# Routing a chunk of tokens inside the biased attention over the next chunk's queries

**Profiler page.** The page is one execution under the profiler, slowest core; times in us unless marked ns, Lnnn a source line. Parts: engine busy times, 40 slices in busy tenths (PEclk is TensorE's granted clock), DMA queues, the critical chain, the costliest instruction groups (busy, mean ns, idle before and its releaser), DMA issues. The chain is left out here.

```text
span 5586.9 us, 110518 instructions
## 1 busy us (share of the span) xinstructions
PE 4787.9 (86%) x39176; PEld 2470.6 (44%) x39176; DVE 4232.6 (76%) x5227; ACT 3090.2 (55%) x5303; POOL 922.4 (17%) x914
## 2 busy tenths in 40 slices
PE   6589999999999999999984336836899987999998
PEld 3233333333333333333333225623556654666666
DVE  4589999999999999999926452346766455887787
ACT  1058888888888888888871111201222224555554
POOL 0000000000000000000005651054331002444443
PEclk8689999999999999999986668968999987999999
DMA  5322332232232222222212005742211012111010
GB/s 184 115 92 90 102 102 99 89 102 97 89 98 83 82 76 83 79 78 81 69 46 67 25 5 177 235 125 73 60 58 32 1 70 71 28 28 28 24 28 20
DMA packets 241233, 431.75 MB, mean 77 GB/s; under 512 B 37545, under 2 KB 142010, under 8 KB 238608
## 3 DMA queue, kind: packets, MB, share of 16 engines
q1 hardware_dynamic: 197024, 355.05, 20.2%
q0 software_dynamic: 26928, 62.99, 3.5%
q10 hardware_dynamic: 16896, 8.39, 0.7%
HBM read 329.23 MB, written 133.89 MB: 83 GB/s over the span
## 5 line engine op out<-in xcount | busy, mean ns | idle before, releaser
L579 DVE TENSOR_REDUCE attn_mpart<-attn_ps_max 128x2 f32<-128x1024 f32 x2048 | 2497.8, 1225 | 119.6 <-PE attn_ps_max L617 111.3
L524 ACT ACTIVATE attn_probs<-attn_ps_exp 128x512 f32<-128x512 f32 x4096 | 2220.7, 595 | 352.4 <-PE attn_ps_exp L633 107.7
L617 PE MATMUL attn_ps_max<-attn_keys,attn_quer 54*128 54x512 f32 x4096 | 1504.8, 461 | 81.2 <-DMA attn_keys<-k_laid 54.1
L633 PE MATMUL attn_ps_exp<-attn_quer,attn_keys 54*128 54x512 f32 x4096 | 1504.8, 450 | 22.4 <-issue 13.6
L648 PE MATMUL attn_ps_out<-attn_probs,attn_vals 128*32 128x256 f32 x16384 | 1320.9, 394 | 8.1 <-ACT attn_o_sb L530 7.5
L633 PEld LDWEIGHTS attn_ps_exp<-attn_quer,attn_keys 54*128 54x128 f32 x4096 | 616.5, 186 | 878.4 <-ACT attn_probs L524 840.0
L617 PEld LDWEIGHTS attn_ps_max<-attn_keys,attn_quer 54*128 54x128 f32 x4096 | 604.5, 190 | 122.4 <-DVE attn_mpart L579 63.5
L648 PEld LDWEIGHTS attn_ps_out<-attn_probs,attn_vals 128*32 128x32 f32 x16384 | 324.4, 108 | 753.1 <-issue 399.5
L1324 POOL DMA_INDIRECT ra_rows<-y_rows,slots x256 | 254.2, 993 | 359.5 <-DVE ra_total L1491 288.1
L1395 PE MATMUL ra_psO<-ra_vals,ra_probT 128*128 128x256 f32 x1152 | 278.5, 388 | 32.9 <-DVE ra_probT L1569 25.7
L808 POOL DMA_INDIRECT x_rows<-disp_pay,slots x256 | 258.6, 1010 | 205.5 <-DVE slots L955 124.1
(11 more groups left out here) (312 smaller groups left out, 5497.5 us busy)
## 6 DMA issues: line engine op xcount, KB each, us to landing
attn_keys<-k_laid SPq DMA_DIRECT2D x256, 304.0 KB
attn_vals<-v_aug SPq DMA_DIRECT2D x128, 512.0 KB, 14.9
attn_keys<-k_laid SPq DMA_DIRECT2D x256, 128.0 KB
x_rows<-attn_zeros POOLq DMA_DIRECT2D x16, 1280.0 KB, 10.0
exp_x<-x_rows SPq DMA_DIRECT2D x64, 320.0 KB
exp_w1w<-in_w SPq DMA_DIRECT2D x64, 256.0 KB
y_rows<-exp_y SPq DMA_DIRECT2D x64, 256.0 KB
q_laid<-proj_parts SPq DMA_DIRECT2D x32, 256.0 KB
```

The costliest lines, as they stand in the source:

```text
L524: act.activation(probs[k % 2][:, j, :], ps_exp[bank_of(g, n)][:, :], ACT.Exp).then_inc(exp_done, 1)
L579: dve.tensor_reduce(mpart[i][:, kb, TC * pair + tile::TC * NPR], ps_max[u % 2][:, :, :], AX, ALU.max).then_inc(unit_read, 1)
L617: mm = pe.matmul(ps_max[u % 2][:, h, :], quer[g][half(h), pair, tile * P:(tile + 1) * P], keys[g % 2][half(h), pair, kb * CH:(kb + 1) * CH ...
L633: pe.matmul(ps_exp[bank_of(g, n)][:, :], keys[g % 2][half(h), pair, k * P:(k + 1) * P], quer[g][half(h), pair, :], start=True, stop=True). ...
```

**Timings so far.**

- median of 3 runs: 5587.06 us
- the profiled execution's own time, its span: 5588.63 us, 5586.9 us
- busy in the whole span: TensorE, VectorE, ScalarE, GpSimd: 86%, 76%, 55%, 17%
- attention's row maxima (L579, VectorE): 2048 x 1225 ns = 2497.8 us
- attention's exponentials (L524, ScalarE): 4096 x 595 ns = 2220.7 us busy
- the last sum of attention copied (L530): ends at about 2903 us
- sends of `dispatch` (L808, GpSimd): 256 x 1010 ns = 258.6 us busy
- experts' first load of sent rows: at 3376.7 us

**Reference program.**

```python
score = einsum('bhsd,bhnd->bhsn', q, k) / scale + bias     # 16 heads of 16
out = einsum('bhsn,bhnd->bhsd', softmax(score), v)
...
x = x + ga * attention(h)
h = _layernorm(x) * (1 + cb) + sb
scores = sigmoid(h @ gate_weight.T)                         # 64 experts
sfc = scores + e_bias
group_scores = top_k(sfc.reshape(T, 8, 8), 2)[0].sum(-1)    # 8 groups of 8
gmask = the 4 best groups
topk_idx = top_k(where(gmask, sfc, 0), 8)
topk_w = 2.5 * scores[topk_idx] / sum
pos = place of the token in its expert's queue; kept if pos < 256
out = sum over the 8 of topk_w * w2(silu(w1 x) * (w3 x))
shared = (silu(h @ shared_gate.T) * (h @ shared_up.T)) @ shared_down.T
x = x + gb * (out + shared)
```

**Change tried.** The routing of chunk c-1 is taken apart into pieces and put between the units of chunk c, c = 1 to 7. Six extra PSUM turns a chunk (two for the heads turned to token order, two for the normalised rows turned back, one for the logits, one for the ranks) take their place in the order of the two unit buffers. VectorE does the arithmetic after a given unit; ScalarE does the one exponential; GpSimd computes the inverse deviation, copies the slots and sends. The attention's sums stay on chip (`r.o`) and no longer go through memory; the normalised, turned rows go to memory (`hT_rows`) for the shared expert. Behind the attention, `shared_expert` routes the last chunk and does the shared expert of all eight. The clearing of the experts' rows is paced by units instead of steps, from one row of zeros.

```diff
+EXTRA = ((0, 4), (0, 6), (0, 20), (0, 22), (1, 6), (2, 6))     # (step of the chunk, key tile)
+HEADS, TURN, LOGITS, RANKS = 0, 2, 4, 5
+ADD_AT, STATS_AT, CENTRE_AT, SCALE_AT, SHIFT_AT, SIGMOID_AT, EXTREMES_AT, ORDER_AT = (
+    (0, 8), (0, 10), (0, 13), (0, 14), (0, 15), (1, 11), (1, 13), (1, 14))
+OPEN_AT, PICK_AT, MASK_AT, WSUM_AT, PLACE_AT, SLOTS_AT = (1, 16), (1, 18), (1, 19), (1, 20), (2, 8), (2, 10)
...
# GpSimd, in bias_attention
+                def route(c):
+                    link = Chain(pool, pool_step, POOL_LINKS * (c - 1), pool_passed, always=True)
+                    hold(pool, stats_set, c, pool_passed)
+                    inverse_deviation(pool, link, r).then_inc(rstd_set, 1)
...
+                    pool.dma_start(hT_rows[:, :, bass.ds((c - 1) * CH, CH)], r.turned()).then_inc(h_stored, 16)
...
+                    hold(pool, slots_set, c, pool_passed)
+                    link(pool.tensor_copy(slots[:, bass.ds((c - 1) * TC, TC), :], r.now[:, :, :]))
+                    send_rows(pool, r, x_rows, scattered)
+                    hold(pool, scattered, SENT * c, pool_passed)
...
# VectorE: some of the pieces
+                def heads(c, i, link):
+                    dve.wait_ge(unit_summed, summed(c, HEADS + i))
+                    for half_ in range(2):
+                        last = divide_heads(dve, link, r, 2 * i + half_, ps_max[extra_buffer(HEADS + i)][:, half_, :])
+                    last.then_inc(unit_read, 1)
+                def add_heads(c, link):
...
+                    link(dve.tensor_tensor(r.heads(), r.heads(), every_tile(mod[:, GA, :]), ALU.mult))
+                    link(dve.tensor_tensor(r.heads(), rows, r.heads(), ALU.add), held=True)
+                    dve.tensor_copy(rows, r.heads())
+                def copy_h(c, k):
+                    dve.wait_ge(unit_summed, summed(c, TURN + k))
+                    dve.tensor_copy(r.turned()[:, k, :], ps_max[extra_buffer(TURN + k)][:, 0, :]).then_inc(unit_read, 1)
...
+                def sigmoid(c, link):
+                    dve.wait_ge(r_exped, c)
+                    link(dve.tensor_scalar_add(r.scores[:, :, :], r.scores[:, :, :], 1.0))
+                    link(dve.reciprocal(r.scores[:, :, :], r.scores[:, :, :]))
...
+                def units(c, g, d, behind=True, first=False, link=None):
                     for u in range(UNITS):
...
                         dve.tensor_reduce(mpart[i][:, kb, TC * pair + tile::TC * NPR], ps_max[buffer][:, :, :], AX,
                                           ALU.max).then_inc(unit_read, 1)
...
+                        if link is not None:
+                            pieces(c, g, u, link)
# TensorE
+                def extra(c, i):
+                    ps = ps_max[extra_buffer(i)]
+                    pe.wait_ge(unit_read, extra_place(c, i) + 1)
+                    if i < TURN:        # 8 transposes of 128 x 128 from r.o
...
+                    elif i < LOGITS:    # 4 transposes from r.pay
...
+                    elif i == LOGITS:   # 8 multiplications, 64 columns each
...
+                    else:               # 2 multiplications, 256 columns each
...
                 def step(c, g, first=False, left=2, routing=True):
                     for k in range(NT):
...
+                        if routing and (g, k) in EXTRA:
+                            extra(c, EXTRA.index((g, k)))
# behind the attention: shared_expert, in TensorE's order
+                for j in range(TC): ...     # the last chunk's heads, turned from r.o
+                gate_up(0)
+                ...                         # the last chunk's rows turned, its logits
+                gate_up(1)
+                down(0)
+                pe.wait_ge(mask_set, 1)
+                ...                         # ranks
+                for c in range(2, NC):
+                    gate_up(c)
+                    down(c - 1)
+                down(last_c)
```

More of the change, by code:

```diff
@@ L386, in bank_of, with __init__, __call__ @@
     return (EXPS * g + n) % EB
-def bias_attention(nc, q_laid, k_laid, m_rows, v_aug, o_rows, x_rows, y_rows):
+class Chain:
+    def __init__(self, eng, semaphore, base=0, passed=None, always=False):
+        self.eng, self.semaphore, self.base, self.n, self.passed, self.always = eng, semaphore, base, 0, passed, always
+    def __call__(self, ins, held=False):
+        self.n += 1
+        ins.then_inc(self.semaphore, 1)
+        self.eng.wait_ge(self.semaphore, self.base + self.n)
+        if self.passed is not None and (held or self.always):
+            self.eng.sem_inc(self.passed, 1)
@@ new lines, in every_tile, with divide_heads, row_statistics @@
+def every_tile(row):
+    return row.unsqueeze(1).to_broadcast([P, TC, row.shape[-1]])
+def divide_heads(dve, link, r, j, ps):
+    heads = ps.rearrange("p (h w) -> p h w", h=H0)
+    link(dve.reciprocal(r.rden[:, j, :], heads[:, :, HD0]))
+    return dve.tensor_tensor(r.heads()[:, j, :].rearrange("p (h d) -> p h d", h=H0), heads[:, :, 0:HD0],
+                             r.rden[:, j, :].unsqueeze(2).to_broadcast([P, H0, HD0]), ALU.mult)
+def row_statistics(dve, link, r, x):
+    for j in range(TC):
+        last = dve.bn_stats(r.stats[:, j, :], x(j))
+    link(last, held=True)
+    for j in range(TC):
+        last = dve.bn_aggr(r.aggr[:, j, :], r.stats[:, j, :])
+    return last
@@ new lines, in inverse_deviation, with centred_rows, normalised_rows @@
+def inverse_deviation(pool, link, r):
+    link(pool.tensor_tensor(r.rstd[:, :], r.aggr[:, :, 1], r.eps[:, :], ALU.add))
+    return pool.tensor_tensor(r.rstd[:, :], r.rstd[:, :], r.power[:, :], ALU.pow)
+def centred_rows(eng, r, x):
+    for j in range(TC):
+        last = eng.tensor_scalar(r.pay[:, j, 0:D], x(j), r.aggr[:, j, 0:1], r.rstd[:, j:j + 1], ALU.subtract, ALU.mult)
+    return last
+def normalised_rows(eng, link, r, x, mod):
+    h = r.pay[:, :, 0:D]
+    link(centred_rows(eng, r, x))
+    link(eng.tensor_tensor(h, h, every_tile(mod[:, CB, :]), ALU.mult))
+    return eng.tensor_tensor(h, h, every_tile(mod[:, SB, :]), ALU.add)
@@ new lines, in pair_extremes, with group_extremes @@
+def pair_extremes(dve, link, r, high, low, n):
+    (h0, l0), (h1, m1, l1) = (high[0], low[0]), (high[1], high[2], low[1])
+    dve.tensor_tensor(h1[:, :, :], h0[:, :, 0:n], h0[:, :, n:2 * n], ALU.max)
+    dve.tensor_tensor(m1[:, :, :], h0[:, :, 0:n], h0[:, :, n:2 * n], ALU.min)
+    link(dve.tensor_tensor(l1[:, :, :], l0[:, :, 0:n], l0[:, :, n:2 * n], ALU.max))
+    link(dve.tensor_tensor(l1[:, :, :], l1[:, :, :], m1[:, :, :], ALU.max))
+def group_extremes(dve, link, r):
+    link(dve.tensor_tensor(r.biased[:, :, :], r.scores[:, :, :], every_tile(r.bias[:, :]), ALU.add))
+    v = r.biased[:, :, :].rearrange("p n (g e) -> p (n g) e", g=NGRP)
+    dve.tensor_tensor(r.hi[:, :, :], v[:, :, 0:4], v[:, :, 4:8], ALU.max)
+    link(dve.tensor_tensor(r.lo[:, :, :], v[:, :, 0:4], v[:, :, 4:8], ALU.min))
+    pair_extremes(dve, link, r, (r.hi, r.hi2, r.mid2), (r.lo, r.lo2), 2)
@@ new lines, in group_order @@
+def group_order(dve, link, r):
+    pair_extremes(dve, link, r, (r.hi2, r.hi3, r.mid3), (r.lo2, r.lo3), 1)
+    link(dve.tensor_tensor(r.gsum[:, :, :].rearrange("p n (g a) -> p (n g) a", a=1), r.hi3[:, :, :], r.lo3[:, :, :],
+                           ALU.add))
+    other = r.gsum[:, :, :].unsqueeze(2).to_broadcast([P, TC, NGRP, NGRP])
+    own = r.gsum[:, :, :].unsqueeze(3).to_broadcast([P, TC, NGRP, NGRP])
+    dve.tensor_tensor(r.ahead[:, :, :, :], other, own, ALU.is_gt)
+    return dve.tensor_tensor(r.tied[:, :, :, :], other, own, ALU.is_equal)
@@ new lines, in open_groups @@
+def open_groups(eng, link, r):
+    link(eng.tensor_tensor(r.tied[:, :, :, :], r.tied[:, :, :, :],
+                           r.below[:, :, :].unsqueeze(1).to_broadcast([P, TC, NGRP, NGRP]), ALU.mult))
+    link(eng.tensor_tensor(r.ahead[:, :, :, :], r.ahead[:, :, :, :], r.tied[:, :, :, :], ALU.add))
+    for w in (4, 2):
+        link(eng.tensor_tensor(r.ahead[:, :, :, 0:w], r.ahead[:, :, :, 0:w], r.ahead[:, :, :, w:2 * w], ALU.add))
+    link(eng.tensor_tensor(r.rank[:, :, :], r.ahead[:, :, :, 0], r.ahead[:, :, :, 1], ALU.add))
+    link(eng.tensor_scalar(r.rank[:, :, :], r.rank[:, :, :], float(TOPG), None, ALU.is_lt))
+    return eng.tensor_tensor(r.open[:, :, :].rearrange("p n (g e) -> p n g e", g=NGRP),
+                             r.biased[:, :, :].rearrange("p n (g e) -> p n g e", g=NGRP),
+                             r.rank[:, :, :].unsqueeze(3).to_broadcast([P, TC, NGRP, GE]), ALU.mult)
@@ new lines, in best_experts, with expert_mask @@
+def best_experts(dve, link, r):
+    for n in range(TC):
+        last = dve.max(out=r.best[:, n, :], in_=r.open[:, n, :])
+    link(last, held=True)
+    for n in range(TC):
+        last = dve.match_replace(out=r.picked[:, n, :], in_to_replace=r.best[:, n, :], in_values=r.open[:, n, :],
+                                 imm_value=TAKEN)
+    link(last)
+def expert_mask(dve, r):
```

(202 more changed lines are left out.)

497 lines of the change are left out of this document (214 added, 283 removed).

**After the run.** New time over old: 1.0517, so slower.

The changed kernel takes 5876.06 us (8 runs, 5868.2 to 5891.29) against 5587.81 us (8 runs, 5580.57 to 5600.03): ratio 1.0517, 95% interval 1.0502 to 1.0532, so 288 us slower.

What follows compares the result with a forecast made beforehand. VectorE, 97% busy, was taken to bound the attention, and hand-overs the stage behind. Attention 241 us longer minus 346 us saved behind gave -105 us: 5482 us, predicted as 5480 us, within 5400 to 5575 us.

Steps and rivals of the forecast that it cites:

- its sum for the attention: In the attention: VectorE's 206 us plus 35 us for TensorE's extra turns and links, together 241 us longer.
- The stage behind the attention: 346 us saved: Behind the attention: hand-overs removed for seven chunks of eight, so 471 us shrink to 125 us, 346 us saved.
- 125 us for what is left of it: Behind the attention: six chunks of shared expert after the wait for the ranks, some 45 + 80 us.
- VectorE's arithmetic in the attention: 206 us longer: In the attention: routing 26 us a chunk plus new copies 3.5 us, 29.5 us times 7, 206 us longer.
- Turns and hand-overs: 35 us: In the attention: six extra TensorE turns and some 43 links a chunk, estimated 5 us a chunk, 35 us.
- lengthens this loop by nearly its own length: In the attention: VectorE, 97% busy, has nowhere to hide added work, so the loop grows by nearly that work's length.
- The way to end slower: Attention: pieces of 2 to 5 us lower TensorE's clock; 400 us more gives about 5640 us; chance of slower 0.11.
- The sends: nothing: In the attention: the sum has no term for seven chunks' sends; only the last chunk's, behind it, count, 49 us.
- The stage behind is a mere chain of hand-overs: Behind the attention: no engine is full in 471 us (GpSimd busy 260 us), so hand-overs between engines set its time.

**Why the prediction was wrong.**

The main cause of the slowdown is the bursts of 32 indirect sends that GpSimd now issues back to back while the attention runs. During each burst, some 40 us, the other engines hardly move (VectorE was busy 8.5 of the 47 us from the start of the first). With those sends left out, the changed kernel took 5604 us instead of 5876 us, 272 us less; such sends added alone to the kernel before made 5596 us into 5896 us, 300 us more. The prediction of 5480 us failed in its sum for the attention: that sum counted VectorE's arithmetic (206 us) and TensorE's extra turns with the links (35 us), and put the sends at nothing, without a reason.

*The stage behind the attention: 346 us saved.* Right: 332 us. It went from 474 to 142 us. I took 125 us for what is left of it. The last chunk's own sends, from 3566.4 to 3607.2 us, hold the others there too, which is the likely reason for the 17 us; VectorE stood idle for 28.5 us there and went on 4.6 us behind the last of them (timeline of the changed kernel, 3566 to 3612 us: start us, length, line, idle before it and what ended it):

```profile
3611.81 0.69 DVE L1222 TENSOR_TENSOR disp_actT<-disp_psU,disp_gate 128x512 f32<-128x512 f32 x1 [28.50 <-remote]
```

Behind those sends the shared expert goes on for 60 us and sets the end of the stage, as predicted.

*VectorE's arithmetic in the attention: 206 us longer.* Nearly right, a little too large. Without the sends, VectorE was busy 1841.55 of 2000 us, of which 1691.0 us were row maxima (1395 x 1224 ns); the rest is 150 us, where the kernel before had 4 us. A chunk took some 368 us in that run, so 2000 us hold 5.4 chunks: 27 us a chunk or 189 us for seven, where I had 29.5 and 206.

*Turns and hand-overs: 35 us.* Too small for the pieces as they were cut. Without the sends the attention still ended 336 us later than before, not 241 us. Some 33 us of that had come by the end of the first chunk, which routes nothing and for which the prediction had no term; the clearing of the slots is now packed into it, but that was not tried by itself. The seven chunks that route took the other 302 us. With one instruction behind each unit, and still without the sends, the same arithmetic cost 98 us less in the attention. So most of what VectorE's arithmetic does not explain lies in how long the pieces are. TensorE waited for row maxima for 64.2 us between 600 and 2600 us with whole pieces, up to 2.9 us at a time, and for 22.5 us, up to 1.4 us, with single instructions. The granted clock is lower too: TensorE spent 358 us of the attention at the lower of its two levels (1.2 and 2.4 GHz) with whole pieces and 200 us with single instructions, and where a unit is made at the lower level it takes 2.16 us instead of 1.23 us. How much of the 98 us is the waits and how much the clock, the runs do not part. The Trainium skill, TensorE: Matmul & The Clock Gate, "HAM oscillation — how this bites in real kernels", tells of a loop whose matrix work waits for transfers again and again and falls back to the slow clock each time. Here the waits are for VectorE, and the trace agrees: mean granted clock 0.94 over 600 to 2600 us with whole pieces, 0.96 with single instructions, 0.99 before.

With single instructions and no sends in the attention the whole took 5484 us, and its attention was 237 us longer than before. That both lie so near the predicted 5480 and 241 us is partly luck: 38 of the 237 us had come by the end of the first chunk, the seven chunks that route took 200 us, and seven chunks' rows were not sent. The 200 us do bear out that work put on VectorE, 189 us here, lengthens this loop by nearly its own length.

*The way to end slower: the clock falls, the attention is 400 us longer and not 241 us.* It came true in part: without the sends the attention was 336 us longer, with more time at the lower clock. But it is not what made 5876 us; that kernel without the sends took 5604 us.

*The sends: nothing.* This is the step that failed, and it was not even written down: GpSimd was seen to be busy for only 260 of the 471 us of the stage behind, so its work was taken to be free beside the other engines.

*The stage behind is a mere chain of hand-overs.* This was right only in part, and its rows could have warned. In the kernel before, the same sends ran there beside VectorE, ScalarE and TensorE, and the waits had long entries with impossible releasers, loads that had ended long before (us in total, times, longest us, 2900 to 3320 us):

```profile
ACT disp_r_exp L824 <- DMA attn_quer<-q_laid: 17.7, 1, 17.7
...
DVE disp_mask L923 <- DMA attn_vals<-v_aug: 16.5, 3, 5.9
```

The trace shows what they are. ScalarE's table load for the shared expert's gates (L830) needs a product that TensorE had finished at 2981.89 us; sends had been going since 2953.1 us, and it started 16.6 us later (timeline of the kernel before, 2972 to 3002 us):

```profile
2980.01 1.88 PE L1030 MATMUL disp_psU<-disp_hT,disp_wu 128*128 128x512 f32 x4
...
2998.47 1.28 ACT L830 ACT_TABLE_LOAD   x1 [24.58 <-DMA v_aug<-proj_vbuf]
```

It was 16 to 17 us late in four of the eight chunks, and each time it started 4 us behind the end of a chunk's sends; in the other four it was 0.1 us late, with sends going in two of these. The router's exponential was 15.3 us late in one chunk and at most 0.3 us in the others; the experts' mask (L923), which waits only for VectorE's own instruction before, started 5 to 6 us after it in five chunks and 0.04 us in three. ScalarE's late starts add up to 83 us of the 474 us, so by this estimate some of the 332 us saved were holds and not hand-overs. No run took the sends out of that stage.

What the runs settle of the hold's nature: it is not the traffic (direct transfers of the same rows, issued by GpSimd back to back: 5594 us), it does not need the rows to be written (row numbers out of range: 5873 us against 5589 us), and it does not come of a single send (one send for every 5 scores: 5627 us, against 5604 us with no sends). It comes of indirect sends issued one every 1.28 us, of which GpSimd is busy 0.97 us. What stays open is the path by which GpSimd's work holds back the others. The trace shows ScalarE and VectorE starting late on what TensorE had multiplied, while TensorE went on promptly after ScalarE. The ends of multiplications are modelled in the trace, so a product could have been late itself; but in the stage behind VectorE also started late on its own instruction before, so that is not all of it.

**What to carry to other kernels.**

Before indirect transfers are moved beside a busy loop, put a burst of them into the loop alone and time it: here that one run showed a loss of 300 us, and spacing the sends gave 249 us of the changed kernel's slowdown back. That kernel, with all rows sent, took 5627 us and so is still no faster than the one before; spaced sends together with single instructions were not run. When work is slipped into a loop that two engines pace together, cut it to single instructions behind each step of the loop; the same arithmetic in pieces of several us cost 98 us more here, with more time at the lower clock. A few very long waits with a releaser that cannot be are a sign of a hold from elsewhere: look at what runs at that time on the engine that nobody waits for.

**What the runs showed of the hardware.**

- Back-to-back indirect sends from GpSimd (one every 1.28 us, 32 in a burst) left TensorE, ScalarE and VectorE busy 13.2, 7.5 and 6.8 us of 47 us in the kernel before, and made exponentials late by 36 to 38 us in each burst of the changed kernel; with one send for every 5 scores the late exponentials of the whole attention came to 3 us.
- The hold is the same whether 5.2 MB or 0.02 MB go through the software queue in the burst (5896 and 5873 us, where the kernel before took 5596 and 5589 us), and is absent with direct transfers at 173 GB/s (5594 us).
- The granted clock fell in the burst from 1.00 to 0.50 and was back at 1.00 some 20 us behind its end; a unit took 2.16 us meanwhile and 1.23 us at 1.00.
